# A two-layer decoder on one core: the tail stages of each token tile moved two rounds earlier

### What does this kernel compute?

```python
# layer 0
x = x + L0_attn(layernorm(x))                  # 16 heads of 128, ALiBi, causal
x = x + L0_xattn(layernorm(x), ctx, mask)      # 16 heads of 16 over 1500 rows, out projection, layer norm
x = x + L0_ffn(layernorm(x))
# layer 1
x = x + L1_attn(layernorm(x))                  # grouped heads; row 56*b+s sees sequences 0..b at position s
x = x + L1_xattn(layernorm(x), ctx)            # mean of a decaying scan over ctx, added; layer norm
x = x + L1_ffn(layernorm(x))

def L0_ffn(x):
    gate, up = bitlinear(x, w_gate), bitlinear(x, w_up)      # ternary weights, 8-bit activations
    return bitlinear(fwht(silu(gate) * up), w_down)          # Walsh-Hadamard transform of 1024

def L1_ffn(x):
    h = x @ W1.T
    q = clip(round(h / 0.1), -32768, 32767)
    return gelu(q * 0.1) @ W2.T
```

### Which lines change?

The offsets of the stages become smaller on all engines, so that a stage that stood at offset 18 stands at 14. The stages of tile 2 from its fourth normalisation to its score and summary now lie inside the loop. In six rounds a piece of other work changes its place (`WEIGHED`) or goes from ScalarE to VectorE (`TAKEN`). Tile 2's gathering, three additions, is on GpSimd; its norms and the gelu steps of tiles 0 and 1 stand elsewhere in the ending. Some buffers and banks are other ones (for tile 2's hidden values, its attended and projected values, and tile 1's second hidden half), and there are 41 fillers instead of 53. The stage lists of GpSimd and most of ScalarE's move in the same way as those shown, and are left out, as are waits that follow the new order.

```diff
+WEIGHED = (14, 26, 38)
+TAKEN = (18, 30, 42)
...
+    pool.wait_ge(s_att, 1)
+    nc.gpsimd.tensor_tensor(prod[:, 0:2 * D], prod[:, 0:2 * D], prod[:, 4 * D:6 * D], ALU.add).then_inc(s_pool, 1)
+    pool.wait_ge(s_pool, 1)
+    nc.gpsimd.tensor_tensor(prod[:, 0:2 * D], prod[:, 0:2 * D], prod[:, 2 * D:4 * D], ALU.add).then_inc(s_pool, 1)
+    pool.wait_ge(s_pool, 2)
+    nc.gpsimd.tensor_tensor(acc, prod[:, 0:D], prod[:, D:2 * D], ALU.add).then_inc(s_acc, 1)
+    root(5, 2)
     root(2, 3)
     root(3, 3)
-    root(4, 3)
-    root(5, 2)
     root(6, 2)
     root(7, 2)
+    root(4, 3)
     root(5, 3)
     root(6, 3)
     root(7, 3)
...
+    def after_exponential(t, o):
+        if o == 6:
+            move_y2(t)
         if o == 8:
-            move_y2(t)
+            move_tw(t)
...
     exponential(PAIRS - 2)
-    move_tw(2)
...
-    move_qkv(2)
+    move_aT(2)
+    nc.scalar.preload_act_table(ACT.Silu)
     move_ctxT(3)
-    move_xbe(2)
-    move_sy(2)
-    nc.scalar.preload_act_table(ACT.Silu)
     move_h(0, 0)
+    move_h(1, 0)
     move_gB(3)
     move_xqT(3)
...
-    back()
-    softmax_exp(2)
+    nc.scalar.preload_act_table(ACT.Gelu_apprx_tanh)
     move_h(0, 1)
     floor_h(0)
-    move_h(1, 0)
+    move_h(1, 1)
+    floor_h(1)
+    act.wait_ge(s_zl, 2)
+    nc.scalar.activation(hz[1], hz[1], ACT.Relu, bias=low[:, 1:2], scale=-1.0).then_inc(s_zh, 1)
+    act.wait_ge(s_zh, 1)
+    nc.scalar.activation(hz[1], hz[1], ACT.Identity, bias=low[:, 2:3], scale=-1.0).then_inc(s_z1, 1)
...
-    move_h(1, 1)
-    nc.scalar.preload_act_table(ACT.Gelu_apprx_tanh)
-    move_aT(2)
     gelu(0)
-    floor_h(1)
+    gelu(1)
     move_tw(3)
...
-    act.wait_ge(s_zl, 2)
-    nc.scalar.activation(hz[1], hz[1], ACT.Relu, bias=low[:, 1:2], scale=-1.0).then_inc(s_zh, 1)
+    back()
+    move_x7T(2)
     move_xbe(3)
-    act.wait_ge(s_zh, 1)
-    nc.scalar.activation(hz[1], hz[1], ACT.Identity, bias=low[:, 2:3], scale=-1.0).then_inc(s_z1, 1)
+    move_h(2, 0)
...
     move_sy(3)
-    gelu(1)
-    back()
     softmax_exp(3)
     nc.scalar.preload_act_table(ACT.Gelu_apprx_tanh)
-    move_x7T(2)
-    move_h(2, 0)
     move_h(2, 1)
     move_aT(3)
...
+    def take_vu(u, r):
+        dve.wait_ge(s_vp, 2 * u + r + 1)
+        dve.wait_ge(s_pv, 2 * (u - 2) + r + 1)
+        nc.vector.tensor_copy(vu[u % 2][:, 2 * r:2 * r + 2, :, 0:XD], A0[0:CT, :].rearrange("p (t h d) -> p t h d", t=2, d=XD)).then_inc(s_vue, 1)
...
+    def first(t, o):
+        if o == 5:
+            butterfly(t, 1)
+            butterfly(t, 2)
     def early(t, o):
         if o == 1:
             divide(t)
-        if o == 3:
+        if o == 2:
             centre_delta(t)
-        if o == 5:
-            scale_gate(t)
-        if o == 6:
+        if o == 4:
+            tangent_to_silu(t)
             times_up(t)
             butterfly(t, 0)
         if o == 8:
-            quantise_hidden(t)
+            normalise4(t)
+        if o == 9:
+            score(t)
         if o == 10:
-            normalise4(t)
-        if o == 11:
-            score(t)
-        if o == 12:
             weights(t)
             attend(t)
             gather(t)
-        if o == 16:
+        if o == 12:
             add_summary(t)
-        if o == 17:
+            scale_summary(t)
+        if o == 13:
             normalise7(t)
     def between(t, o):
-        if o == 3:
-            add_delta(t)
+        if o == 2:
+            quantise(t)
+        if o == 6:
+            quantise_hidden(t)
     def late(t, o):
         if o == 3:
-            quantise(t)
+            scale_gate(t)
         if o == 5:
-            tangent_to_silu(t)
-        if o == 6:
-            butterfly(t, 1)
-            butterfly(t, 2)
+            scale_hidden(t)
         if o == 7:
-            scale_hidden(t)
-        if o == 9:
             add_down(t)
-        if o == 13:
+        if o == 11:
             add_proj(t)
-        if o == 16:
+        if o == 12:
             add_normalised(t)
...
+        if s in WEIGHED:
+            weigh(s // 2, s % 2)
+            add_delta(s // 12 - 1)
         clip(s)
+        if s in TAKEN:
+            take_vu(s // 2 + 1, s % 2)
...
-        weigh(s // 2, s % 2)
+        if s not in WEIGHED:
+            weigh(s // 2, s % 2)
...
+    weights(2)
+    attend(2)
+    weigh(B * UPB - 1, 0)
     clip(PAIRS - 2)
-    weigh(B * UPB - 1, 0)
+    weigh(B * UPB - 1, 1)
     clip(PAIRS - 1)
-    weigh(B * UPB - 1, 1)
     take_raw(7)
     divide(3)
-    dve.wait_ge(s_kve, 6)
-    spread(2, 0, 6, q1[:, :])
+    add_proj(2)
     keep_weighted(B - 1)
     centre_delta(3)
     add_delta(3)
     quantise(3)
-    total(2, 0, 6)
+    add_summary(2)
...
-    below(2)
...
     for k in range(3):
         butterfly(3, k)
-    weights(2)
-    attend(2)
+    dve.wait_ge(s_zl, 1)
+    nc.vector.tensor_scalar(hz[0], hz[0], 65535.0, -32768.0, ALU.min, ALU.add).then_inc(s_hq, 2)
+    scale_summary(2)
...
     link(nc.vector.reciprocal(qs[:, 6, 3:4], qs[:, 5, 3:4]))
...
-    dve.wait_ge(s_zl, 1)
-    nc.vector.tensor_scalar(hz[0], hz[0], 65535.0, -32768.0, ALU.min, ALU.add).then_inc(s_hq, 2)
...
-    gather(2)
+    add_normalised(2)
...
     moments(4, 3, xs[:, 3, :])
-    dve.wait_ge(s_aT, 3)
+    normalise7(2)
     normalise4(3)
-    add_proj(2)
-    add_summary(2)
...
     spread(3, 0, 6, T1[0:TT, 0:D])
...
     spread(3, 6, 8, T1[0:TT, 0:D])
     total(3, 0, 8)
     below(3)
-    add_normalised(2)
     weights(3)
-    normalise7(2)
     attend(3)
     gather(3)
     clip_hidden(2, 0)
     clip_hidden(2, 1)
-    last_add(0)
     add_proj(3)
     add_summary(3)
+    scale_summary(3)
     add_normalised(3)
+    last_add(0)
     last_add(1)
     normalise7(3)
...
+    def soon(t, o):
+        if o == 1:
+            turn_context(t)
     def early(t, o):
         if o == 1:
-            turn_context(t)
-        if o == 2:
             turn_divided(t)
-        if o == 5:
-            gate_up(t, 0)
-        if o == 7:
-            hadamard(t)
-        if o == 9:
-            down_proj(t)
-        if o == 10:
-            turn_x4(t)
-        if o == 11:
-            project_in(t)
-        if o == 13:
-            project_attended(t)
-        if o == 18:
-            turn_x7(t)
-    def late(t, o):
-        if o == 2:
-            project_o(t)
-        if o == 4:
+        if o == 3:
             spread_scale(t)
             turn_xq(t)
+        if o == 4:
+            gate_up(t, 1)
+        if o == 7:
+            turn_xq2(t)
+        if o == 8:
+            turn_x4(t)
+        if o == 9:
+            project_in(t)
+        if o == 11:
+            project_attended(t)
+        if o == 14:
+            turn_x7(t)
+    def late(t, o):
+        if o == 1:
+            project_o(t)
+        if o == 3:
+            gate_up(t, 0)
         if o == 5:
-            gate_up(t, 1)
+            hadamard(t)
+        if o == 7:
+            down_proj(t)
         if o == 8:
-            turn_xq2(t)
+            project_qkv(t)
+        if o == 9:
+            project_out(t)
         if o == 10:
-            project_qkv(t)
-        if o == 11:
-            project_out(t)
-        if o == 12:
             turn_attended(t)
...
     scores(PAIRS - 2)
     weighted_values(PAIRS - 3)
-    turn_x4(2)
     scores(PAIRS - 1)
     weighted_values(PAIRS - 2)
-    project_qkv(2)
+    turn_attended(2)
     weighted_values(PAIRS - 1)
-    keep_warm(3)
+    keep_warm(2)
     turn_context(3)
...
-    keep_warm(4)
+    project_attended(2)
     turn_divided(3)
-    project_in(2)
-    keep_warm(1)
+    keep_warm(3)
     pe.wait_ge(s_cTe, 8)
...
-    project_out(2)
     hidden(0, 0)
-    keep_warm(4)
+    hidden(1, 0)
+    keep_warm(1)
     spread_scale(3)
     turn_xq(3)
     pe.wait_ge(s_xqe, 4)
-    pe.wait_ge(s_sye, 3)
+    pe.wait_ge(s_x4d, 3)
...
         widen(0, half, pst[:, half, :]).then_inc(s_gate, 1)
...
         widen(1, half, psa[:, 2 + half, :]).then_inc(s_up, 1)
     pe.wait_ge(s_gbe, 4)
     hidden(0, 1)
-    hidden(1, 0)
-    keep_warm(2)
-    keep_warm(3)
+    hidden(1, 1)
+    keep_warm(5)
...
         hadamard3(half)
-    hidden(1, 1)
-    keep_warm(2)
+    keep_warm(9)
...
         turn_xq23(half)
-    keep_warm(1)
-    pe.wait_ge(s_z, 1)
+    pe.wait_ge(s_z, 4)
...
         down3(half)
-    turn_attended(2)
-    keep_warm(1)
-    project_attended(2)
-    keep_warm(2)
+    keep_warm(9)
     turn_x4(3)
-    keep_warm(1)
-    pe.wait_ge(s_tw, 12)
-    pe.wait_ge(s_q2e, 5)
+    pe.wait_ge(s_tw, 10)
...
-    pe.wait_ge(s_z, 3)
+    pe.wait_ge(s_tw, 12)
...
+    turn_x7(2)
     pe.wait_ge(s_ws, 8)
...
-    keep_warm(2)
-    pe.wait_ge(s_z, 4)
+    hidden(2, 0)
     pe.wait_ge(s_xbe, 8)
...
-    keep_warm(12)
+    hidden(2, 1)
     pe.wait_ge(s_kve, 7)
     hidden_part(0, 0)
     hidden_part(0, 1)
-    keep_warm(3)
-    turn_x7(2)
-    keep_warm(1)
-    hidden(2, 0)
-    hidden(2, 1)
-    keep_warm(4)
+    pe.wait_ge(s_z, 5)
+    hidden_part(1, 0)
+    keep_warm(8)
     turn_attended(3)
     keep_warm(1)
     project_attended(3)
```

(159 more changed lines are left out.)

### What does the profiler show before the change?

The page is one execution under the profiler, slowest core; times in us unless marked ns, Lnnn a source line. Parts: engine busy times, 40 slices in busy tenths (PEclk is TensorE's granted clock), DMA queues, the critical chain, the costliest instruction groups (busy, mean ns, idle before and its releaser), DMA issues.

```text
span 484.3 us, 16348 instructions
## 1 busy us (share of the span) xinstructions
PE 461.9 (95%) x7039; PEld 402.0 (83%) x7045; DVE 351.5 (73%) x755; ACT 306.2 (63%) x581; POOL 24.0 (5%) x45
## 2 busy tenths in 40 slices
PE   6999999999989999999999999999999999985997
PEld 3999999999868988888888889788888788773675
DVE  6666887887647774467875668985867985798972
ACT  4777787878656666765666565567566666446622
POOL 2000000000100000000000001100001100000110
DMA  6566452100501112211111111111111100000000
GB/s 191 145 243 217 165 171 87 53 26 22 229 0 46 45 45 54 80 45 45 45 45 46 46 45 45 45 46 46 46 45 45 44 3 4 3 0 2 1 11 28
DMA packets 12235, 30.85 MB, mean 64 GB/s; under 512 B 1666, under 2 KB 4867, under 8 KB 11396
## 3 DMA queue, kind: packets, MB, share of 16 engines
q1 hardware_dynamic: 11716, 29.08, 18.6%
q0 software_dynamic: 192, 0.51, 0.3%
q10 hardware_dynamic: 256, 0.23, 0.1%
HBM read 29.35 MB, written 0.46 MB: 62 GB/s over the span
## 4 chain that ended last, share of the span: by engine, by line
PE 76%; DVE 15%; ACT 4%; issue 2%; DMA 1%; POOL 0%; SPq 0%; DVEq 0%; ACTq 0%; POOLq 0%
PE psa L1441 11%; PE psb L1431 11%; PE psa L1505 9%; PE psb L1523 7%; PE psa L1350 7%; PE psa L1363 4%; PE pst L1372 4%; PE psb L1403 3%; PE psa L1383 2%; PE psb L1714 2%; PE psa L1763 1%; DVE smem L985 1%; PE pst L1590 1%; PE psb L1394 1%; DVE scratch L958 1%
## 5 line engine op out<-in xcount | busy, mean ns | idle before, releaser
L1441 PE MATMUL psa<-wkv,cx 128*125 128x256 f32 x552 | 75.1, 285 | 1.0 <-ACT smem L644 0.7
L1431 PE MATMUL psb<-cx,wkv 128*128 128x500 f32 x276 | 74.5, 405 | 0.0
L1441 PEld LDWEIGHTS psa<-wkv,cx 128*125 128x125 f32 x552 | 69.3, 186 | 3.9 <-ACT shared L644 1.5
L1431 PEld LDWEIGHTS psb<-cx,wkv 128*128 128x128 f32 x276 | 48.3, 188 | 11.7
L1505 PE MATMUL psa<-qb,kx 32*125 32x112 f32 x1536 | 54.7, 279 | 1.8 <-ACT shared L645 0.8
L985 DVE TENSOR_SCALAR shared<-shared,top 125x896 f32<-125x896 f32 x48 | 30.8, 683 | 35.1 <-ACT shared L645 35.0
L1505 PEld LDWEIGHTS psa<-qb,kx 32*125 32x125 f32 x1536 | 46.3, 183 | 6.1 <-issue 2.5
L497 ACT ACTIVATE vmem<-psa 125x512 f32<-125x512 f32 x46 | 27.5, 598 | 37.0 <-PE psa L1441 36.8
L1350 PE MATMUL psa<-cx 128*128 128x448 f32 x192 | 43.0, 373 | 0.4 <-DVE cx L789 0.4
L985 DVE TENSOR_SCALAR smem<-smem,top 125x896 f32<-125x896 f32 x48 | 30.7, 681 | 13.1 <-ACT smem L645 12.4
L1350 PEld LDWEIGHTS psa<-cx 128*128 128x128 f32 x192 | 34.8, 188 | 3.5 <-DVE cx L789 0.9
(11 more groups left out here) (337 smaller groups left out, 844.4 us busy)
## 6 DMA issues: line engine op xcount, KB each, us to landing
ring<-ctx_t_dram SPq DMA_DIRECT2D x24, 500.0 KB, 3.5
whd<-wqk_dram SPq DMA_DIRECT2D x16, 256.0 KB, 2.7
qb<-wvp_dram SPq DMA_DIRECT2D x8, 256.0 KB, 3.0
whd<-wo_dram SPq DMA_DIRECT2D x16, 128.0 KB, 2.7
wraw<-w_dram SPq DMA_DIRECT2D x2, 1024.0 KB, 5.9
mats_sb<-mats_dram SPq DMA_DIRECT2D x1, 1536.0 KB, 8.7
wraw<-gate_dram SPq DMA_DIRECT2D x1, 1024.0 KB, 6.6
wraw<-up_dram SPq DMA_DIRECT2D x1, 1024.0 KB, 6.5
```

The source lines that it names most:

```text
L1431: last = nc.tensor.matmul(bank[:, 0:UT], wkv[a][:, 0, c, m * P:(m + 1) * P], cx[b][u % 2][:, c, :], start=(a == b and c == 0), stop=(a == ...
L1441: last = nc.tensor.matmul(bank[0:CT, t * D:(t + 1) * D], cx[b][u % 2][:, c, a0:a0 + CT], wkv[a][:, 1, c, :], start=(a == b and c == 0), st ...
```

### How long did it take before?

| | |
|---|---|
| median of three runs | 486.99 us (486.82 to 487.66) |
| the profiled execution | 486.12 us, span 484.3 us |
| TensorE (PE) busy | 461.9 us (95%) |
| VectorE (DVE) busy | 351.5 us (73%) |
| ScalarE (ACT) busy | 306.2 us (63%) |
| GpSimd (POOL) busy | 24.0 us (5%) |
| chain that ended last, by engine | PE 76%, DVE 15%, ACT 4% |

### What happened to the run time?

Run time stayed within half a per cent, up by 0.38%.

| | before | after |
|---|---|---|
| median | 487.0 us (486.13 to 490.81, 20 runs) | 488.99 us (486.46 to 491.33, 20 runs) |
| ratio of after to before | | 1.0038, 95% interval 1.0022 to 1.0054 |
| the profiled execution | 486.12 us, span 484.3 us | 489.02 us, span 487.0 us |
| mean granted clock of TensorE, profiled execution | 1.000 | 0.993 |

The kernel became slower by 2.0 us. The middle half of its times spans 2.6 us (487.86 to 490.48) against 0.6 us before (486.79 to 487.39), though the extremes lie about as far apart. The times of after follow the granted clock, that is, the share of TensorE's full clock that the chip let it have, averaged over the execution: three executions at a mean of 1.000 took 486.46 to 486.60 us, the five at 0.993 took 488.78 to 489.14 us, the three at 0.986 took 491.23 to 491.33 us.

What follows compares the result with a forecast made beforehand. TensorE was taken to bound the loop, and the third and fourth tiles' chains of small operations sharing VectorE the ending. Loop 4.5 us longer, ending 5.8 us shorter: -1.3 us, so 485.7 us, range 483.6 to 488.0.

Steps and rivals of the forecast that it cites:

- TensorE sets the time in the loop, and the moved third-tile work lengthens it by 4.5 us: Loop: TensorE busy all 40.00 us of both stretches; four third-tile matmul groups enter from the ending, net 4.5 us.
- The ending becomes shorter by 5.8 us: Ending: third and fourth tiles' chains of small operations, sharing VectorE, set it; last hidden layer starts some 5.8 us earlier.
- The two steps inside that sum: Ending, fourth tile: quantisation scale 2.5 us earlier, counted from the loop's end; then its spread about 5.2 us earlier.
- GpSimd's three additions fit under the last exponentials: Third tile's gathering, moved to GpSimd: its three additions should fit under the last exponentials.
- The time on the other side: Butterflies one round before Hadamard product hold VectorE, TensorE waits about 1 us per tile; with slow GpSimd gathering, 488.5 us.

### Why was the prediction wrong?

The forecast was 485.7 us, 1.3 us faster; measured were 488.99 us, 2.0 us slower. The main cause is TensorE's clock in the ending (the stretch written out behind the loop, for what is left of the third and fourth of the four token tiles), which fell to half in stretches. With the gaps of TensorE there filled by 33 further fillers, and nothing else changed, the kernel took 486.68 us, 2.3 us less, at a granted clock of 1.000 in 11 of 12 executions; the changed kernel itself had that in 3 of 20.

- *TensorE sets the time in the loop, and the moved third-tile work lengthens it by 4.5 us.* Right in kind, somewhat small: the first matmul behind the loop moved from 407.00 to 412.13 us, by 5.1 us (by 4.9 to 5.3 us in the traces of the variants). From one matmul of the first attention, at 105.6 us in both traces, to there, TensorE's busy time rose from 295.40 to 299.51 us, by 4.1 us, and its idle time from 5.97 to 7.06 us. So the work was priced somewhat too high, and 1.1 us of waiting was put at nothing. The longest new waits: the transposes of the cross attention's result, now ahead of the key projection, wait 1.1 us for VectorE in each of two rounds, while waits of 0.7 us in the old order have gone.
- *The ending becomes shorter by 5.8 us.* This is the step that failed, since it took every matmul of the ending at full clock. From the first matmul behind the loop to the transposes ahead of the last hidden layer the kernel before took 473.50 - 407.00 = 66.50 us. The profiled execution of the changed one took 476.16 - 412.13 = 64.03 us, a gain of 2.5 us. With the gaps filled it is 473.88 - 412.23 = 61.65 us, a gain of 4.85 us; the 2.4 us between are the clock's. With eight fillers in a single gap, in an execution that kept full clock by itself, it is 61.67 us as well, so it is the clock that shortens the ending and not the fillers.
- *The two steps inside that sum.* The scale of the fourth tile's second quantisation was to come 2.5 us earlier, its spread (the products for its attention scores) 5.2 us, both counted from the loop's end. At full clock, with the gaps filled, they came 1.9 and 4.2 us earlier, and with the additions taken from GpSimd as well 2.4 and 4.7 us.
- *Where the clock cost it.* In the profiled execution the clock fell to 0.50 behind a gap of 1.97 us, and the fourth tile's down_proj took 1.92 us instead of 1.15 at full clock; then behind a gap of 1.15 us, and the first half of the third tile's last hidden layer took 3.45 instead of 2.04 us. Both lie on the chain that ended last. Set against the execution with eight fillers at full clock, the first had cost 0.8 us by the spread (38.85 us behind the loop's end instead of 38.07), and the second the other 1.6 us: the summary of the context comes behind that half on TensorE, and ScalarE takes the fourth tile's softmax only behind the summary, so VectorE stood idle for 2.97 us, instead of 1.39 at full clock. Five fillers in that one gap brought the median to 487.26 us; eight in the first gap alone left it at 489.21 us. That the clock follows how busy the engine has lately been, on two levels, 1.2 and 2.4 GHz, and that the moment of a change varies because the monitor behind it does not start anew with the kernel, is what the Trainium skill says on its page "TensorE: Matmul & The Clock Gate" (What's actually happening). The trace agrees on the two levels (0.50 and 1.00); the monitor's timing no run here shows.
- *GpSimd's three additions fit under the last exponentials.* They did not. They took 1.63, 1.54 and 1.00 us against 0.69, 0.69 and 0.43 on VectorE, and beside them two clips of VectorE took 2.40 instead of 1.28 us and its product with the weights 1.21 instead of 0.67 us, so that the last weighted values came late. With two of the three additions left out, at full clock, the time was 485.61 us, 1.07 us less; with all three on VectorE it was 485.86 us, 0.8 us less. VectorE lost the time in two instructions, a clip of 1.70 instead of 0.68 us and the product, and each ended about 0.5 us behind the addition beside it. The Trainium skill, on its page "SBUF — State Buffer" (SBUF: two separate sides), says that VectorE and GpSimd share a pair of ports, and that where a VectorE instruction needs the pair (in a two-port mode, or with two inputs in SBUF, against a GpSimd instruction that reads SBUF), whichever starts first has it for its whole instruction and the other is blocked. The two ends agree with that, and so does a product that began ahead of GpSimd's first addition and took its usual 0.67 us.
- *The time on the other side.* The risk named was TensorE waiting for the butterflies (the steps of the Walsh-Hadamard transform), with a slow GpSimd, at 488.5 us. That time was nearly met, but mainly for another reason: waits for the butterflies in the loop were 0.6 us in three tiles together. The slow GpSimd was real.

So the sum, at full clock: 5.1 of loop, less 4.85 of ending, is about +0.3 us instead of -1.3, and the executions at a clock of 1.000 say the same (486.46 to 486.60 us against 486.12 to 486.35 before). The clock adds 2.3 us to the changed kernel's median. The kernel before also loses some of its clock: four of 35 executions kept 1.000, and its median lies some 0.7 us above them. That is why 2.0 us are left. Of the 3.3 us between forecast and measurement the clock is thus about half, 1.6 us; 0.95 us is the ending at full clock, where GpSimd has 0.5 us of it, and 0.6 us the loop. At full clock, then, the forecast gain would not have come either.

Filled and with the additions on VectorE the kernel takes 485.86 us. Its ending is then 5.35 us shorter than before (473.42 - 412.27 = 61.15 us), near the 5.8 us forecast, but the loop takes 5.3 us of that back. Most of what it is ahead by, it owes to the clock that it keeps: on the same chip the kernel before took 487.34 us in the median, and 486.14 and 486.20 us in its two executions at full clock.

Open: the kernel before has a longer gap ahead of the same transposes (2.79 us), and in its profiled execution the clock stayed at 1.00 behind it; behind a gap of 1.15 us ahead of the same hidden half the clock fell in one execution and stayed in another. So what else, besides a gap, decides on the fall is not shown. Which of the gaps decides besides the one ahead of that hidden half was not taken apart, nor was the softmax ahead of the summary tried.

### What carries over to other kernels?

Where TensorE waits in a chain of small steps, price its matmuls at half clock too, and look at the granted clock of several executions: a spread that follows the clock is a sign that gaps want filling, and fillers put into time in which TensorE waits anyway cost 0.1 to 0.2 us here (486.68 us in the median against 486.46 to 486.60 us at the same clock). When work is moved forward and its fillers are cut, look at each gap that it leaves, above all ahead of matmuls on the path. Work handed to GpSimd isn't free for VectorE: look at what VectorE does at that moment.

### What did the runs show of the hardware?

The same kernel, with no change, took 486.46 to 491.33 us, and the time went with the granted clock of the execution (1.000 to 0.986). The clock fell behind gaps of 1.97 and 1.15 us in one execution of the changed kernel; it did not behind one of 2.79 us in an execution of the kernel before, nor behind the same 1.15 us in an execution with eight more fillers ahead of it. In an execution with the 1.15 us gap filled, it was at half from 432.5 us on, behind waits of only 0.60, 0.56 and 0.45 us with little work between them. A 512-wide f32 addition of 112 partitions took 1.54 to 1.63 us on GpSimd, beside VectorE's work, and 0.69 us on VectorE. One of VectorE's f32 clips, begun while such an addition ran on GpSimd, took 1.70 instead of 0.68 us and ended 0.49 us behind it.
